# Global attentions of a four-level hybrid: one burst of values and denominators for eight chunks, and the second level's PSUM banks divided two and four instead of three and three

## The chip, the cores and the metric

The kernel runs as one program on 8 cores of one Trainium2 chip. Each core computes on its own and writes a part of the output; no core waits for another. The metric is the device time in microseconds of the slowest core. TensorE does the matrix products (and loads their weights), VectorE and ScalarE the work on their results, GpSimd some sums between buffers, SyncE issues transfers. PSUM, where matmuls write, has 8 banks of 512 fp32 values in each of 128 partitions; SBUF is the working memory.

## The reference

The input is (2, 64, 56, 56) in fp32: two batches of 3,136 tokens with 64 channels. Four levels follow one another: a windowed attention behind a group norm, a triplet of convolution gates, and then

```
t = t + _L2_attn_ref(_ln_t(t), ...)   # 8 heads of width 32, softmax over all 3,136 tokens; gated feed-forward
t = t + _L2_ffn_ref(_ln_t(t), ...)    # mixture of 8 experts, top 2
t = t + _L3_attn_ref(_ln_t(t), ...)   # 8 heads of width 8, softmax over all 3,136 tokens
t = t + _L3_ffn_ref(_ln_t(t), ...)    # mixture of 8 experts, top 2
```

Both attentions are global and of the plain kind: `softmax(q k^T * scale) v`, then a projection. The change touches these two alone.

## The kernel before

Four cores work on each batch. Each computes the second level's attention for all 3,136 queries of its batch, and the third level's attention for its own 784 queries. Both are built by one function, `attention` (line 1072), with `hd` 32 and 8.

**Steps and slots.** The keys are cut into 25 chunks (`NCH`) of 128, the last one padded. The queries are cut into blocks of `TB` = 448 (second level, 7 blocks) or 392 (third level, 2 blocks). A step is one head and one block: 56 steps in the second level, 16 in the third. A slot is one chunk of a step; slots are numbered through, n = 25 g + c. Each engine has a program of its own, written as a loop over the slots with the same numbering, and the engines meet by semaphores.

**In one slot** TensorE computes the scores of a chunk, transposed (keys on partitions, queries along the row), into one of `RING` = 3 banks of `psS` (`scores`, line 1340); ScalarE takes the exponential into one of `PROBS` = 16 buffers `prob` in SBUF (line 1432). TensorE waits before the scores of slot n until the exponential of slot n - 3 has released the bank.

**Maxima.** A row in the query matrix carries the negated maximum of each query, so that the exponential needs no bias. The maxima are computed ahead in a first pass: in each slot TensorE also issues the next of the `items`. An item is a product of queries and keys whose rows VectorE reduces to maxima (lines 1325 and 1462), or a part of the next head's projection, made of two matmuls (line 1312), whose upper part ScalarE copies (line 1410) and whose lower part VectorE takes (line 1455). Items share `M_BUFS` buffers of `GB` banks of `psM`: 3 of 1 in the second level, 2 of 2 in the third. There are 27 items a step in the second level. VectorE reduces the partial maxima of a block (line 1469), and SyncE copies them into the query matrix's row (line 1242), which is waited for by the scores of the step concerned.

**Values.** The products of exponentials and values are column-tiled: four matmuls with 32 columns of weights each go to four strips of one bank, `psO`, one strip for each of four chunks (`weigh`, line 1355). They are fp32 and appear as two instructions each, so a round is eight instructions. The 24 first chunks make `ROUNDS` = 6 rounds a step; round r is issued in slot 4 r + 3 + `LAG`, with `LAG` = 4. The 25th chunk is divided among the four strips by queries (`last_chunk`, line 1376), four matmuls over 112 queries (98 in the third level), in slot 24 + `LAG` = 28 of the step, that is, in the next step's fourth slot. ScalarE copies the bank to `O` in the same slot (line 1416).

**Denominators.** In the third level the values have a ninth column of ones, so the denominators come with the values. In the second level (`APART`) they have a bank of their own, `psD`: GpSimd adds the exponentials of two chunks (line 1233, 12 pairs a step, 8 buffers), and TensorE multiplies four such sums by ones in one round (`sum_weights`, line 1366). There are three rounds a step, in slots 13 and 21 and, with the last chunk, in slot 31, where ScalarE then copies the bank (`out`, line 1416).

**Banks of PSUM.** Second level: 3 for scores, 3 for items, 1 for values, 1 for denominators, all 8. Third level: 3, 4 and 1.

**The end of a head.** SyncE stores the four strips of each step and loads those of a whole head back rearranged (lines 1248 to 1277). VectorE adds the sides (line 1491), inverts the denominators (lines 1478 and 1480) and divides (line 1498), in slots fixed relative to the head's end (`T_ADD` and the like), between its maxima. In the second level this falls once in seven steps.

Of the kernel before, what the change touches and what calls it, by code (L numbers as in the profile page):

```python
# [24 lines left out]
NCH = -(-N // P)  # L25
# [954 lines left out]
def values_width(hd):  # L980

    return hd if hd == COL else hd + 1
# [86 lines left out]
SIDES = P // COL  # L1069


def attention(nc, core, name, hd, Tk, Tq, steps, parts, V, part, part_den, den_rec, normed):
# [13 lines left out]
    QC = P if NQ == N else NQ // 7  # L1086
    QW = -(-NQ // QC) * QC
    VN = values_width(hd)
    RING, PROBS, LAG = 3, 16, 4
    SUMS, DEN_LAG = 8, 6  # L1090
    O_RING = 3
    ROUNDS, PAIRS = NCH // SIDES, NCH // 2
    DENS = PAIRS // SIDES
    M_BUFS, GB = (3, 1) if APART else (2, 2)
    PIECE = hd * NQ // P
    DP = 112
    scale = float(hd) ** -0.5
# [51 lines left out]
    def at(lag):  # L1149
        out = {}  # L1150
        for g in range(STEPS):
            out.setdefault(NCH * g + lag, []).append(g)
        return out
    value_rounds = [at(SIDES * r + SIDES - 1 + LAG) for r in range(ROUNDS)]
    den_rounds = [at(2 * SIDES * r + 2 * SIDES - 1 + DEN_LAG) for r in range(DENS - 1)] if APART else []
    END, DEN_END = NCH - 1 + LAG, NCH + 6
    step_ends, copies = at(END), at(END)
    den_ends, stores = (at(DEN_END), at(DEN_END + 1)) if APART else ({}, at(END + 1))
    LAST_END = DEN_END if APART else END

    AFTER = NCH * steps + LAST_END + 1 - NCH
    T_LOAD, T_DEN, T_REC, T_REC_BACK, T_ADD, T_DIVIDE, T_NORMED = (AFTER + x for x in (1, 12, 13, 20, 15, 29, 30))
# [6 lines left out]
    with ExitStack() as ctx:  # L1169
# [130 lines left out]
        def _(pe):  # L1300
# [42 lines left out]
            def values(g, c):  # L1343
                first = (g // steps * NCH + c) * VN
                return V[:, first:first + COL]
# [36 lines left out]
            for n in range(SLOTS + LAST_END + 1 - NCH):  # L1382
                if n < SLOTS:
                    scores(n)
                    for m in items_at(n):
                        item(m)
                for r in range(ROUNDS):
                    for g in value_rounds[r].get(n, ()):
                        weigh(g, r)
                for r, rounds in enumerate(den_rounds):  # L1390
                    for g in rounds.get(n, ()):
                        sum_weights(g, r)
                for g in step_ends.get(n, ()):
                    last_chunk(g, psO, values(g, NCH - 1)).then_inc(weighed, 1)
                for g in den_ends.get(n, ()):
                    sum_weights(g, DENS - 1)
                    last_chunk(g, psD, tail_ones[:]).then_inc(den_summed, 1)

        @block.scalar
        def _(act):  # L1400
# [19 lines left out]
            for n in range(SLOTS + LAST_END + 1 - NCH):  # L1420
                if n < SLOTS:
                    act.wait_ge(s_ready, n + 1)
                    if n >= PROBS:

                        act.wait_ge(weighed, n - PROBS + 1)
                        if APART:
                            g, c = divmod(n - PROBS, NCH)
                            if c < NCH - 1:
                                act.wait_ge(paired, PAIRS * g + c // 2 + 1)
                            else:  # L1430
                                act.wait_ge(den_summed, (DENS + 1) * (g + 1))
                    act.activation(prob[:, n % PROBS, :], psS[:, n % RING, 0:TB], ACT.Exp, scale=scale).then_inc(exp_done, 1)  # L1432
                    for m in items_at(n):
                        take_upper(m)
                for g in copies.get(n, ()):
                    act.wait_ge(weighed, NCH * (g + 1))
                    out(g, psO, O, o_copied)
                for g in den_ends.get(n, ()):
                    act.wait_ge(den_summed, (DENS + 1) * (g + 1))
                    out(g, psD, D, d_copied)  # L1440

# [676 lines left out]
```

## Time and profile before

| | |
|---|---|
| median of 2 runs | 2704.54 us (2700.16 to 2708.91) |
| the profiled execution, whole | 2707.04 us |
| its span on the slowest core (core 0) | 2705.3 us |
| spans of the 8 cores | 2689.9 to 2705.3 us |
| granted TensorE clock, mean of each core | 0.897 to 0.901 |
| busy in the span: TensorE, VectorE, ScalarE, GpSimd | 86%, 64%, 55%, 32% |

The profile is of one execution, on the core that took longest. A span is the time from the core's first instruction to its last. The slots of the second level's attention run from about 708 to 1938 us of the span, those of the third level's from about 2326 to 2636 us. Matmuls are pipelined: the record of one lasts longer than the distance to the next one's start, so starts are what is to be compared, and a TensorE that is busy all the time can still wait between starts. A granted clock of 1.00 is 2.4 GHz and one of 0.50 is 1.2 GHz; values between them are means over a stretch.

### The profile page before, as it was taken

Reading aid. Unit: us, or ns where it says so; the run is one execution under the profiler, and the core shown is the slowest. Engines: PE = TensorE matmul, PEld = TensorE weight load, DVE = VectorE, ACT = ScalarE, POOL = GpSimd, SP = SyncE. Lnnn points to the kernel's source line nnn. Section 1 sums busy time; section 2 is a strip of 40 time slices with the busy share of each in tenths; the row PEclk is TensorE's granted clock in tenths of the full one; section 3 lists DMA queues with packets and bytes.
Section 4 is the critical chain, followed back from the end, with each engine's and each line's share of the span. In section 5 each row is a group of like instructions: output and inputs, shape, how many; then the busy total and the mean of one; then the engine's idle time right before and its main releaser. Section 6 shows DMA issues by size and latency. Waiting matters only on the chain. (4 is left out here: it accounts for less than half of the span.)

```text
span 2705.3 us, 47108 instructions; the slowest of 8 cores (2689.9 to 2705.3 us)
## 1 busy us (share of the span) xinstructions
PE 2334.8 (86%) x16365; PEld 1368.3 (51%) x16365; DVE 1743.9 (64%) x4106; ACT 1483.2 (55%) x3217; POOL 879.0 (32%) x807
## 2 busy tenths in 40 slices
PE   3588888746999999999999999999676996999994
PEld 1476676534555454545455454554245554555542
DVE  4576676553777878787777778677134553888752
ACT  4277776512466666666666666666412552466661
POOL 1110010000566666666666666666400000100000
PEclk9798998855799999999999999999875895799995
DMA  4110110013001001010100101010113002000001
GB/s 148 52 38 36 47 38 37 14 35 65 4 12 37 23 12 48 12 48 12 43 17 15 48 12 48 12 43 18 53 48 65 1 1 59 4 18 14 13 19 27
DMA packets 97831, 87.61 MB, mean 32 GB/s; under 512 B 65176, under 2 KB 87674, under 8 KB 96034
## 3 DMA queue, kind: packets, MB, share of 16 engines
q1 hardware_dynamic: 97594, 84.59, 11.2%
q8 instruction: 132, 2.16, 0.3%
q14 instruction: 105, 0.86, 0.1%
HBM read 46.35 MB, written 26.63 MB: 27 GB/s over the span
## 5 line engine op out<-in xcount | busy, mean ns | idle before, releaser
L1432 ACT ACTIVATE a_prob<-a_psS 128x448 f32<-128x448 f32 (+1 forms) x1800 | 873.6, 535 | 556.1 <-PE a_psS L1340 544.6
L1462 DVE TENSOR_REDUCE a_part_max<-a_psM 128x1 f32<-128x448 f32 (+1 forms) x1600 | 1004.6, 673 | 262.4 <-PE a_psM L1325 256.1
L1233 POOL TENSOR_TENSOR a_sums<-a_prob 128x448 f32<-128x448 f32 x672 | 765.7, 1145 | 477.5 <-ACT a_prob L1432 474.1
L1340 PE MATMUL a_psS<-a_QS,a_KS 128*128 128x448 f32 (+1 forms) x1800 | 704.1, 404 | 14.4 <-DMA a_QS<-a_neg 9.3
L1325 PE MATMUL a_psM<-a_KS,a_QS 96*128 96x448 f32 (+1 forms) x1792 | 645.7, 390 | 20.1 <-DVE a_part_max L1462 13.8
L1340 PEld LDWEIGHTS a_psS<-a_QS,a_KS 128*128 128x128 f32 x1800 | 335.3, 189 | 453.4 <-ACT a_prob L1432 381.3
L1355 PE MATMUL a_psO<-a_prob,a_V 128*32 128x448 f32 (+1 forms) x3456 | 406.3, 542 | 0.0
L1325 PEld LDWEIGHTS a_psM<-a_KS,a_QS 96*128 96x128 f32 (+1 forms) x1792 | 337.3, 191 | 102.7 <-DVE a_part_max L1462 71.8
L511 ACT ACTIVATE na_S<-na_S,na_low 112x280 f32<-112x280 f32 x448 | 224.1, 524 | 123.1 <-DVE na_low L543 121.0
L434 PE MATMUL na_psS<-na_KS,na_QS 128*112 128x280 f32 x448 | 179.5, 402 | 70.8 <-DMA na_KS<-scratch_na_qk 70.6
L445 PE MATMUL na_psT<-ident,na_S 112*100 112x112 f32 (+1 forms) x1344 | 217.3, 277 | 11.5 <-ACT na_probT L499 9.7
L445 PEld LDWEIGHTS na_psT<-ident,na_S 112*100 112x100 f32 (+1 forms) x1344 | 154.2, 133 | 26.9 <-issue 13.3
L1366 PE MATMUL a_psD<-a_sums,a_ones 128*32 128x448 f32 x1344 | 161.1, 551 | 0.0
L964 POOL MEMSET m_Taug<- 1x3136 f32 (+1 forms) x2 | 3.5, 1725 | 400.1 <-POOLq L95 400.1
L434 PEld LDWEIGHTS na_psS<-na_KS,na_QS 128*112 128x112 f32 x448 | 85.9, 192 | 92.6 <-DMA na_KS<-scratch_na_qk 74.2
L1355 PEld LDWEIGHTS a_psO<-a_prob,a_V 128*32 128x32 f32 x3456 | 68.1, 108 | 121.1 <-issue 83.4
L543 DVE CUSTOM_DVE_ANT_0 na_S<-na_psS,T 112x280 f32<-112x280 f32 x224 | 96.3, 445 | 42.0 <-issue 41.1
L543 DVE CUSTOM_DVE_ANT_0 na_S<-na_psS,R 112x280 f32<-112x280 f32 x224 | 96.5, 444 | 40.7 <-issue 39.2
L1895 DVE TENSOR_TENSOR m_hidden<-m_gelu,m_pw 128x392 f32<-128x392 f32 x136 | 70.8, 560 | 65.3 <-PE m_pw L1784 52.1
L1455 DVE TENSOR_TENSOR a_KS<-a_psM,a_KS 32x448 fp32r<-32x448 f32 x112 | 67.9, 616 | 67.8 <-ACT a_KS L1410 66.6
L1831 ACT ACTIVATE m_gelu<-m_pu,m_b1s 128x392 f32<-128x392 f32 x136 | 73.4, 585 | 69.5 <-PE m_pu L1777 69.2
L499 ACT ACTIVATE na_probT<-na_psT 100x336 f32<-100x336 f32 x252 | 109.6, 435 | 0.6 <-PE na_psT L445 0.6
(273 smaller groups left out, 2132.8 us busy)
## 6 DMA issues: line engine op xcount, KB each, us to landing
scratch_a_part<-a_O SPq DMA_DIRECT2D x56, 224.0 KB
a_sides<-scratch_a_part SPq DMA_DIRECT2D x8, 1568.0 KB, 7.0
scratch_na_qk<-np_parts SPq DMA_DIRECT2D x14, 448.0 KB, 2.7
na_QS<-scratch_na_qk SPq DMA_DIRECT2D x32, 196.0 KB
na_KS<-scratch_na_qk SPq DMA_DIRECT2D x32, 196.0 KB
scratch_a_den<-a_D SPq DMA_DIRECT2D x224, 1.8 KB
a_QS<-a_neg SPq DMA_DIRECT2D x200, 0.5 KB, 2.0
a_rec<-scratch_a_rec SPq DMA_DIRECT2D x8, 392.0 KB
```

The source lines that it names most:

```text
L434: pe.matmul(psS[0:QT, s % BANKS, 0:KT], QS[b][:, QT * t:QT * t + QT], k[:, FIRST_Y[ty]:FIRST_Y[ty] + KY, FIRST_X[tx]:FIRST_X[tx] + KX], st ...
L445: mm = pe.transpose(psT[0:KX * r, s % BANKS, QT * n:QT * n + QT], S[:, s % RING, VR * n:VR * n + KX * r], core.ident[0:QT, 0:QT])
L499: return act.activation(out, in_, ACT.Copy)
L511: act.activation(S[:, s % RING, :], S[:, s % RING, :], ACT.Exp, scale=-1.0, bias=low[:, s % RING:s % RING + 1]).then_inc(exp_done, 1)
L543: dve.tensor_tensor_reduce(S[:, s % RING, :], psS[0:QT, s % BANKS, 0:KT], bias[hp % 2][:, place_of(*divmod(t, TILES_X)), :], 1.0, 3.0e38, ...
L1233: pool.tensor_tensor(sums[:, k % SUMS, :], prob[:, n % PROBS, :], prob[:, (n + 1) % PROBS, :], ALU.add).then_inc(paired, 1)
L1325: mm = pe.matmul(psM[0:QC, bank + i, 0:KB], QS[u % 2][SPLIT_ROWS, QC * c:QC * (c + 1)], KS[u % 2][SPLIT_ROWS, KB * kb:KB * (kb + 1)], star ...
L1340: pe.matmul(psS[:, n % RING, 0:TB], KS[u % 2][:, P * c:P * (c + 1)], QS[u % 2][:, TB * s:TB * (s + 1)], start=True, stop=True).then_inc(s_ ...
L1355: mm = pe.matmul(psO[COL * i:COL * (i + 1), 0:TB], values(g, c), prob[:, (NCH * g + c) % PROBS, :], start=(r == 0), stop=False, skip_group ...
L1366: mm = pe.matmul(psD[COL * i:COL * (i + 1), 0:TB], ones[:], sums[:, (PAIRS * g + SIDES * r + i) % SUMS, :], start=(r == 0), stop=False, sk ...
L1432: act.activation(prob[:, n % PROBS, :], psS[:, n % RING, 0:TB], ACT.Exp, scale=scale).then_inc(exp_done, 1)
L1462: dve.tensor_reduce(part_max[0:QC, seg[0] % 2, at:at + len(pairs)], psM[0:QC, bank:bank + len(pairs), 0:KB], AX.X, ALU.max).then_inc(item_ ...
```

## The change

The rounds of values and denominators are no longer issued one by one. Two rounds of values (`GROUP` = 2, eight chunks) and, in the second level, the round of denominators that belongs to the same eight chunks are issued right behind one another, in slots 13, 21 and 30 of a step. The last group of a step also has the last chunk of the values and of the denominators. For this the lag is 6 slots and there are 20 buffers of exponentials instead of 16. ScalarE copies the values in slot 30 and the denominators in slot 31; SyncE stores behind slot 32 in both levels, which was 32 and 29. The second level has two banks for scores, was three, and four for items, was three; the third level keeps its banks.

```diff
-    RING, PROBS, LAG = 3, 16, 4
-    SUMS, DEN_LAG = 8, 6
+    RING, PROBS, LAG = (2, 20, 6) if values_width(hd) == hd else (3, 20, 6)
+    SUMS, GROUP = 8, 2
...
-    M_BUFS, GB = (3, 1) if APART else (2, 2)
+    M_BUFS, GB = (4, 1) if APART else (2, 2)
...
-    value_rounds = [at(SIDES * r + SIDES - 1 + LAG) for r in range(ROUNDS)]
-    den_rounds = [at(2 * SIDES * r + 2 * SIDES - 1 + DEN_LAG) for r in range(DENS - 1)] if APART else []
-    END, DEN_END = NCH - 1 + LAG, NCH + 6
-    step_ends, copies = at(END), at(END)
-    den_ends, stores = (at(DEN_END), at(DEN_END + 1)) if APART else ({}, at(END + 1))
-    LAST_END = DEN_END if APART else END
+    END = NCH - 1 + LAG
+    groups = [range(f, f + GROUP) for f in range(0, ROUNDS, GROUP)]
+    group_starts = [at(GROUP * SIDES * (k + 1) - 1 + LAG) for k in range(len(groups) - 1)] + [at(END)]
+    o_copies, d_copies, stores = at(END), at(END + 1) if APART else {}, at(END + 2)
+    LAST_END = END + 1
...
-                for r in range(ROUNDS):
-                    for g in value_rounds[r].get(n, ()):
-                        weigh(g, r)
-                for r, rounds in enumerate(den_rounds):
-                    for g in rounds.get(n, ()):
-                        sum_weights(g, r)
-                for g in step_ends.get(n, ()):
-                    last_chunk(g, psO, values(g, NCH - 1)).then_inc(weighed, 1)
-                for g in den_ends.get(n, ()):
-                    sum_weights(g, DENS - 1)
-                    last_chunk(g, psD, tail_ones[:]).then_inc(den_summed, 1)
+                for k, rounds in enumerate(groups):
+                    for g in group_starts[k].get(n, ()):
+                        for r in rounds:
+                            weigh(g, r)
+                        ends = k == len(groups) - 1
+                        if ends:
+                            last_chunk(g, psO, values(g, NCH - 1)).then_inc(weighed, 1)
+                        if APART:
+                            sum_weights(g, k)
+                            if ends:
+                                last_chunk(g, psD, tail_ones[:]).then_inc(den_summed, 1)
...
-                for g in copies.get(n, ()):
+                for g in o_copies.get(n, ()):
                     act.wait_ge(weighed, NCH * (g + 1))
                     out(g, psO, O, o_copied)
-                for g in den_ends.get(n, ()):
+                for g in d_copies.get(n, ()):
```

## Rows read from the trace of the kernel before

**Rows 1.** Windows: stretches of second and third attention; columns name busy us (instructions).

```profile
core 0: us, PE busy (x) PEld busy (x) DVE busy (x) ACT busy (x) POOL busy (x), PEclk, DMA share, GB/s
1000.00:1200.00 200.00, 197.21 (x1277) 99.66 (x1273) 151.62 (x266) 125.10 (x260) 122.70 (x109) 1.00 0.11 34
2400.00:2500.00 100.00, 95.25 (x586) 54.69 (x584) 81.50 (x113) 68.51 (x157) 0.00 (x0) 1.00 0.08 16
```

**Rows 2.** Grouped lines, 800 to 1800 us: count, busy us, mean ns, idle before.

```profile
L1462 DVE TENSOR_REDUCE a_part_max<-a_psM 128x1 f32<-128x448 f32 x1129 | 644.3, 617 | 182.9 <-PE a_psM L1325 178.6
L1432 ACT ACTIVATE a_prob<-a_psS 128x448 f32<-128x448 f32 x1128 | 559.9, 545 | 340.8 <-PE a_psS L1340 335.3
```

**Rows 3.** Timeline of TensorE, second attention: start us, us, then the operation.

```profile
1103.03 0.37 PE L1340 MATMUL a_psS<-a_QS,a_KS 128*128 128x448 f32 x1
1103.24 0.37 PE L1325 MATMUL a_psM<-a_KS,a_QS 96*128 96x448 f32 x1
1103.54 0.96 PE L1355 MATMUL a_psO<-a_prob,a_V 128*32 128x448 f32 x8
1104.43 0.47 PE L1340 MATMUL a_psS<-a_QS,a_KS 128*128 128x448 f32 x1
1104.74 0.56 PE L1312 MATMUL a_psM<-a_Tk,a_parts 128*128 128x448 f32 x2
...
1111.70 0.38 PE L1376 MATMUL a_psD<-a_prob,a_tail_ones 128*32 128x112 f32 x8
1112.00 0.47 PE L1340 MATMUL a_psS<-a_QS,a_KS 128*128 128x448 f32 x1
```

**Rows 4.** Timeline of ScalarE, the same stretch.

```profile
1104.94 0.54 ACT L1432 ACTIVATE a_prob<-a_psS 128x448 f32<-128x448 f32 x1 [0.94 <-PE a_psS L1340]
...
1110.07 1.41 ACT L1432 ACTIVATE a_prob<-a_psS 128x448 f32<-128x448 f32 x3
```

**Rows 5.** Timeline of TensorE in the last step of the second attention.

```profile
1930.61 0.88 PE L1340 MATMUL a_psS<-a_QS,a_KS 128*128 128x448 f32 x3
1931.72 0.47 PE L1340 MATMUL a_psS<-a_QS,a_KS 128*128 128x448 f32 x1 [0.23 <-ACT a_prob L1432]
...
1936.39 0.96 PE L1355 MATMUL a_psO<-a_prob,a_V 128*32 128x448 f32 x8
1937.17 0.37 PE L1376 MATMUL a_psO<-a_prob,a_V 128*32 128x112 f32 x8
1937.36 0.94 PE L1366 MATMUL a_psD<-a_sums,a_ones 128*32 128x448 f32 x8
```

**Rows 6.** Timeline of ScalarE: copies of the values, one a step.

```profile
864.00 0.54 ACT L1416 ACTIVATE a_O<-a_psO 128x448 f32<-128x448 f32 x1
887.25 0.55 ACT L1416 ACTIVATE a_O<-a_psO 128x448 f32<-128x448 f32 x1
...
1019.44 0.54 ACT L1416 ACTIVATE a_O<-a_psO 128x448 f32<-128x448 f32 x1
...
1922.26 0.54 ACT L1416 ACTIVATE a_O<-a_psO 128x448 f32<-128x448 f32 x1
...
1937.61 0.54 ACT L1416 ACTIVATE a_O<-a_psO 128x448 f32<-128x448 f32 x1 [0.57 <-PE a_psO L1376]
```

**Rows 7.** VectorE's timeline, and a window of its work on the combined sides.

```profile
877.72 1.44 DVE L1478 TENSOR_TENSOR a_den<-a_den 112x28 f32<-112x28 f32 x3
...
1105.94 0.62 DVE L1455 TENSOR_TENSOR a_QS<-a_psM,a_QS 32x448 fp32r<-32x448 f32 x1 [1.56 <-ACT a_QS L1410]
...
876.00:898.00 22.00, 6.45 (x4) 1.00 0.14 49
```

**Rows 8.** Timeline of TensorE in the third attention.

```profile
2449.42 0.87 PE L1355 MATMUL a_psO<-a_prob,a_V 128*32 128x392 f32 x8
2450.22 0.45 PE L1340 MATMUL a_psS<-a_QS,a_KS 128*128 128x392 f32 x1
```

**Rows 9.** Windows: windowed attention, and first maxima of the third; columns as in rows 1.

```profile
410.00:480.00 70.00, 58.80 (x735) 49.20 (x734) 44.39 (x252) 48.13 (x117) 6.33 (x9) 0.85 0.09 34
2310.00:2320.00 10.00, 9.25 (x19) 4.03 (x18) 9.08 (x10) 0.00 (x0) 0.02 (x1) 0.50 0.01 2
```

## The prediction

> **What bounds the kernel now.** I read the windows first. In a stretch of the second level's attention TensorE is busy 197 of 200 us at a granted clock of 1.00, VectorE 152, ScalarE 125, GpSimd 123 [rows 1]. So TensorE sets the pace and three engines follow it; the share of each says how much room a faster TensorE has: VectorE a quarter, the other two over a third. The grouped lines give the work of one step (25 chunks of keys for 448 queries): 1,128 exponentials in 1,000 us are 45.1 steps of 22.2 us, and hold 644 us of maxima, 14.3 a step [rows 2]. Then the order on TensorE: in quick succession a matmul starts every 0.21 us; a burst of four column-tiled matmuls (eight instructions) starts 0.30 after the matmul ahead of it, the next score follows 0.89 later, and the one after that 0.31 later [rows 3]. So one burst costs 0.30 + 0.89 + 0.31 less two ordinary starts of 0.21, 1.09 us. Where two bursts are adjacent, as at the very end of the stage, the second starts 0.78 after the first, and one over 112 queries adds 0.19 [rows 5]. A change of shape costs 0.31 us.
>
> **The change, part by part, per step of the second level.**
>
> *Fewer bursts.* Now there are six rounds of values, the last chunk, two rounds of denominators and one more with its last chunk: ten places where TensorE changes shape. Afterwards there are three. Seven times 0.31 is 2.2 us of TensorE time less. The columns stay the same.
>
> *Two banks for scores.* This is the part that decides. A score waits until the exponential two before it is done (three before it now). The loop of one bank is read from the trace: a score's start to its exponential 0.51 us [rows 3, 4], the exponential 0.54 to 0.55 alone [rows 4], hand-back about 0.05 (the rest of the sum that the tail shows, below), sum 1.11. The trace shows the same sum with three banks, where no maxima are left: three scores start together at 1930.61 and the fourth, held by ScalarE, at 1931.72, 1.11 later [rows 5]. With three banks that is 0.37 a chunk, under the 0.41 that TensorE takes for a score and a maximum, and hidden. With two it is 0.555 a chunk, and not hidden: TensorE, ScalarE and VectorE stand idle in turns.
>
> One cycle of eight chunks, t being the start of the first score behind a burst: the scores start at t, 0.51, 1.11, 1.62, 2.22, 2.73, 3.33, 3.84. The maximum behind the eighth starts 0.31 later, the burst 0.30 after that [rows 3], and the burst of three rounds lasts 0.78 + 0.78 + 0.89 = 2.45 to the next score. Together 6.90 us. The third cycle has nine chunks (4.44 us to its last score) and the long burst: 0.78 + 0.78 + 0.19 + 0.78 and 0.30 from the last small one to the next score [rows 3, 5], 2.83. Together 7.88. Sum of the three: 21.7.
>
> *What ScalarE does between.* Exponentials in a queue take 0.43 each (three in 1.41) [rows 4]. Two upper parts of a projection and the copy of the denominators, 0.43 each, come between exponentials in a loop that has only 0.25 us of room in two chunks; going through the starts with one inserted, the last score of the cycle comes 0.2 to 0.35 later. Three of them: 0.75. The copy of the values waits for a count that the long burst reaches in its middle, and is hidden under its rest. Step: 22.4 us.
>
> *Maxima with four banks.* During a burst VectorE uses up what lies ready. From the last maximum ahead of a burst to the first behind it are 0.30 + 2.45 + 0.31 us; with up to four items of 0.57 (14.3 us for 25) in reserve it idles about 0.9 us per burst even then. It has the room: 16.8 busy (152 of 200 us [rows 1], 9.0 steps), up to 1.5 of waits for ScalarE in the projections (one of 1.56 is shown [rows 7]) and 2.9 of idle time are 21.1, under 22.4. The fourth bank takes away the short stops behind projections, and I cost it at nothing more, since scores, not maxima, set the pace; if the cover of the score loop went, it would be worth those 0.1 to 0.2 us a step.
>
> *Head ends.* Seven steps now take 155.4 us, 22.2 on average, the one with the combination of a head's sides 23.25 [rows 6]. That is VectorE, which combines the sides between maxima. I carry 2.5 us per head for it afterwards: the combination and division take 6.45 us and the denominators 1.44 [rows 7], 7.9 in all, of which a seventh, 1.1, is in the 21.1; two such steps need 2 x 20.0 + 7.9 = 47.9 against 2 x 22.4, 3.1 us more, less a little that the fourth bank takes up. Lower bound 0, upper 5. So seven steps: 7 x 22.4 + 2.5 = 159.3, which is 3.9 more than now; over 48 steps +27. The six steps near the end that have no such work take what TensorE's starts add up to (54 of 0.21, eight bursts of 1.09, the last chunks about 1.8), 21.8, and later 22.4: +4.
>
> *The last steps,* without maxima, take 15.35 (one is shown, [rows 6]) to 17; the score loop keeps them near 21.4. About 1.3 such steps: +6. Behind the last score the same matmuls remain: 0.
>
> *The longer lag, 20 buffers of weights, stores a slot-count later* cost nothing: a chunk is weighed six slots behind its exponential and its buffer is wanted again seven slots after that, over 3 us both; GpSimd has 13.6 us of sums [rows 1] in 22.4. SP's stores come behind the same slot in the second level, three slots later in the third, where the ring of three outputs has two steps of room.
>
> *Third level.* It keeps three score banks and two buffers of two maxima. Four of seven shape changes per step go: at the same 0.31 (its burst is followed by a score after 0.80 [rows 8], where the second level has 0.89) that is 1.2 us x 16 steps = 20 us if TensorE alone bound it. But VectorE is busy 81.5% and TensorE 95% there [rows 1], with only two buffers under a burst of 0.80 + 0.68 us (0.78 by 392/448). I take 8; bounds 0 and 20.
>
> **Sum** against the profiled 2707.0 us: +27 + 4 + 6 - 8 = +29; against the median of 2704.5 that is 2733. The profiled execution lies 2.5 us above the median, so the two agree.
>
> **A rule against the cover.** The windows show the clock at 1.00 through both attentions [rows 1], but 0.85 in the windowed attention, where TensorE stops for ScalarE and transfers, and 0.50 in a stretch where it runs four matmuls and then waits for VectorE, though busy 9.25 of 10 us [rows 9]. The new loop also has a short stop in every chunk. The Trainium skill ("TensorE: Matmul & The Clock Gate", A second HAM failure mode: psum-queue depth-cycling) says that short idle times between groups that cycle through PSUM banks can make the clock swing between its two levels. I keep the 1.00 that the attentions' own rows show, since the stops here are tenths of a microsecond; by that rule the sum would be the last rival's.
>
> **Rivals.**
>
> *TensorE stays the bound.* The score loop is covered, perhaps because hand-backs are quicker than the 1.11 says. Then 56 x 2.2 + 20 us go: 2563. For it: the 197 of 200 us. Against it: the 1.11 us, seen at work in the tail. Chance 0.08. The Trainium skill ("TensorEngine Tiling (Array Packing)", Key Properties) says that a change of tiling mode drains the engine; by that alone this would be the result, and the 0.31 us agrees with it.
>
> *The score loop without its additions.* The copies fall into bursts and the fourth maximum bank hides the head ends: 21.6 a step, 56 x -0.6 + 6 - 12 = -40: 2665, at best 2645. Chance 0.15.
>
> *It cancels out* within 10 us: 0.05.
>
> *VectorE becomes the bound, and it gets slower by over 2%.* Place: the maxima behind a burst. VectorE begins its eight or nine items 0.7 us after the first score and stands behind a projection's wait and a head's adds (four operations in 6.45 us [rows 7]); TensorE, in order, holds its next score for a maximum bank, and with two score banks each such stop falls on the step in full. Point: from 23.3 a step, today's worst step [rows 6], in all 56: +1.1 x 56 + 6 - 8 = +60: 2765, up to 2785. Against it: 21.1 is under 22.4. Chance 0.17.
>
> *The clock falls.* At a mean of 0.92, half way from the windowed attention's 0.85 [rows 9] to 1.00, one sixth of the time is at half speed; a step wholly at it doubles 8.2 us of bursts and adds 4 us to the loop: a sixth of 12 is +2 a step, 2733 + 112 = 2845. Chance 0.05.
>
> **How the numbers follow.** The forecast has 0.50, its own range 2712 to 2757. A measurement of this kernel tells about 2% from no change, so the borders are 2650 and 2759. Faster: 0.08 and half of the second rival, 0.15. Slower: three quarters of VectorE's case, the clock's, and 0.02 of the forecast's upper edge, 0.20. Same: 0.65. The range leaves out the first rival, the clock and the outer part of the second and fourth: 2660 to 2783.
>
> **What would show it.** In the trace after, three burst places a step; inside them 0.78 us from round to round; between them scores 0.5 to 0.6 apart, started when ScalarE releases them (now they never are in this stretch); VectorE's share down to 73% or less, its waits for TensorE longer; clock 1.00; steps of 22.4 with one or two of 24; the last steps over 21; third-level steps shorter by 0.3 to 0.6. Scores less than 0.5 apart would refute the loop, a clock under 1.00 or many stops of the maxima for VectorE the rest.

## The result

| | before | after |
|---|---|---|
| median of the runs on one chip | 2710.29 us | 2726.05 us |
| the profiled execution, whole | 2707.04 us | 2724.98 us |
| its span on the slowest core | 2705.3 us (core 0) | 2723.2 us (core 7) |

The changed kernel takes 1.0051 [1.0035, 1.0067] of the time of the kernel before: about 14 us more, a small loss that is measured clearly. Here and below a ratio compares runs of one chip, and its brackets are the 95% interval. In some executions the cores of one die show a lower granted clock and take some per cent longer; the medians of this table contain them, the ratios leave them out.

The shares of busy time over the span (TensorE 86%, VectorE 63%, ScalarE 55%, GpSimd 32%) hardly tell the two kernels apart; neither do the windows of the two attentions (core 7, columns as in [rows 1]):

```profile
1000.00:1200.00 200.00, 195.58 (x1275) 99.87 (x1274) 147.12 (x264) 126.34 (x258) 123.77 (x108) 1.00 0.12 35
2400.00:2500.00 100.00, 94.00 (x578) 56.42 (x577) 81.95 (x117) 65.63 (x154) 0.00 (x0) 1.00 0.07 15
```

A TensorE that is "busy" 195.6 of 200 us still waits between starts. What it waits for stands in the table of waits (800 to 1800 us: total us, times, longest; PEld is the loading of a matmul's weights), here the changed kernel's and below it one line of the kernel before:

```profile
DVE a_part_max L1461 <- PE a_psM L1324: 206.5, 143, 2.3
PEld a_psS L1339 <- ACT a_prob L1431: 180.9, 507, 1.0
...
PEld a_psM L1324 <- DVE a_part_max L1461: 10.9, 37, 0.7
```

```profile
PEld a_psS L1340 <- ACT a_prob L1432: 264.7, 367, 0.7
```

507 scores waited for ScalarE and only 37 maxima for VectorE. The sums alone prove nothing, as the kernel before has more of this wait in total, in 367 places. There most of it lies behind bursts: the weights of the next score wait while the matmuls of the burst still run, and no score starts late for it (0.89 us behind the start of the burst, [rows 3]). In the changed kernel the waits for ScalarE lie between the scores, where they hold starts. That is on TensorE's timeline, one cycle of eight chunks between two bursts:

```profile
1144.63 0.47 PE L1339 MATMUL a_psS<-a_QS,a_KS 128*128 128x448 f32 x1
1144.94 0.37 PE L1324 MATMUL a_psM<-a_KS,a_QS 96*128 96x448 f32 x1
1145.14 0.36 PE L1339 MATMUL a_psS<-a_QS,a_KS 128*128 128x448 f32 x1
...
1145.73 0.47 PE L1339 MATMUL a_psS<-a_QS,a_KS 128*128 128x448 f32 x1
...
1146.24 0.40 PE L1339 MATMUL a_psS<-a_QS,a_KS 128*128 128x448 f32 x1
...
1148.47 0.39 PE L1339 MATMUL a_psS<-a_QS,a_KS 128*128 128x448 f32 x1
...
1148.98 0.96 PE L1354 MATMUL a_psO<-a_prob,a_V 128*32 128x448 f32 x8
```

Scores start 0, 0.51, 1.10, 1.61 ... 3.84 us after the first. The eight exponentials beside them take 4.30 us, where eight in a queue would take about 3.6 (an estimate from the three in 1.41 us of [rows 4]):

```profile
1145.14 4.30 ACT L1431 ACTIVATE a_prob<-a_psS 128x448 f32<-128x448 f32 x8 [2.23 <-PE a_psS L1339]
```

To put the difference somewhere, I take from each profiled execution three medians over its eight cores: the second attention from its first exponential to its last copy of values; inside it the cycle of seven steps, one head, between copies of values; and the third attention, bounded in the same way.

| us | second attention | cycle of 7 | third attention |
|---|---|---|---|
| before | 1229.9 | 155.4 | 310.2 |
| after | 1248.0 | 156.6 | 305.4 |

So +18 in the second level, -5 in the third. The sum, +13, is nearly the measured loss of 14; what lies outside the two stages adds nothing that stands out from its own variation between cores.

### The profile page after: what moved, and what is told of

The parts are those of the page before. It is cut to its first block and busy times, and to the rows that moved or that the text cites. A ratio compares the mean times of both kernels' runs of the same rounds, so it can differ in the third digit from the quotient of the medians.

```text
span 2723.2 us, 47100 instructions; the slowest of 8 cores (2699.6 to 2723.2 us)
## 1 busy us (share of the span) xinstructions
PE 2331.6 (86%) x16365; PEld 1386.0 (51%) x16365; DVE 1723.2 (63%) x4106; ACT 1491.3 (55%) x3217; POOL 882.6 (32%) x807
## 5 line engine op out<-in xcount | busy, mean ns | idle before, releaser
L1461 DVE TENSOR_REDUCE a_part_max<-a_psM 128x1 f32<-128x448 f32 (+1 forms) x1600 | 986.9, 673 | 289.1 <-PE a_psM L1324 284.2
L1431 ACT ACTIVATE a_prob<-a_psS 128x448 f32<-128x448 f32 (+1 forms) x1800 | 884.7, 536 | 499.2 <-PE a_psS L1339 440.1
L1339 PE MATMUL a_psS<-a_QS,a_KS 128*128 128x448 f32 (+1 forms) x1800 | 726.9, 418 | 37.7 <-ACT a_prob L1431 25.5
L1354 PE MATMUL a_psO<-a_prob,a_V 128*32 128x448 f32 (+1 forms) x3456 | 362.7, 537 | 0.0
L1354 PEld LDWEIGHTS a_psO<-a_prob,a_V 128*32 128x32 f32 x3456 | 90.4, 109 | 166.1 <-issue 104.8
```

Source lines behind the costliest of these rows:

```text
L1339: pe.matmul(psS[:, n % RING, 0:TB], KS[u % 2][:, P * c:P * (c + 1)], QS[u % 2][:, TB * s:TB * (s + 1)], start=True, stop=True).then_inc(s_ ...
L1354: mm = pe.matmul(psO[COL * i:COL * (i + 1), 0:TB], values(g, c), prob[:, (NCH * g + c) % PROBS, :], start=(r == 0), stop=False, skip_group ...
L1461: dve.tensor_reduce(part_max[0:QC, seg[0] % 2, at:at + len(pairs)], psM[0:QC, bank:bank + len(pairs), 0:KB], AX.X, ALU.max).then_inc(item_ ...
```

## Experiments

Each is the changed kernel with other numbers in one of three places: banks (`RING` for scores, `M_BUFS` for items), the slots of the bursts (V a round of values, D one of denominators, L the last chunk, T its denominators), and the slots in which VectorE works at the end of a head. All three profile columns are medians over eight cores, as above. The first four rows were on one chip, the next four on a second, the last three on a third.

| | bursts a step | banks, scores and items | second attention | cycle | third | ratio to before |
|---|---|---|---|---|---|---|
| e1_bursts_33 | 3 | 3, 3 | 1249.1 | 158.2 | 305.8 | 1.0051 [1.0032, 1.0071] |
| e2_banks_24 | 10 | 2, 4 | 1263.9 | 159.1 | 310.7 | 1.0123 [1.0093, 1.0153] |
| e5_two_three | 3 | 2, 3 | 1281.8 | 161.4 | 305.6 | none, see there |
| e6_pairs_33 | 6 | 3, 3 | 1213.0 | 153.5 | 305.8 | 0.9917 [0.9893, 0.9941] |
| e3_nine_banks | 3 | 3, 4 | 1166.9 | 146.9 | 305.6 | 0.9731 [0.9685, 0.9777] |
| e4_third_only | 10 | 3, 3 | 1229.2 | 155.4 | 305.4 | 0.9977 [0.9956, 0.9998] |
| e7_pairs_spread | 6 | 3, 3 | 1212.8 | 153.3 | 305.8 | 0.9916 [0.9883, 0.9949] |
| e8_after_spread | 3 | 2, 4 | 1260.4 | 158.1 | 305.8 | 1.0080 [1.0054, 1.0106] |
| e9_pairs_den | 6 | 3, 3 | 1202.7 | 151.7 | 305.7 | 0.9880 [0.9848, 0.9911] |
| e10_after_den | 3 | 2, 4 | 1268.9 | 159.1 | 305.5 | 1.0134 [1.0103, 1.0164] |
| e11_before_den | 10 | 3, 3 | 1234.6 | 155.7 | 305.3 | 0.9999 [0.9975, 1.0022] |

### The two halves of the change: the bursts alone, the banks alone

```diff
 e1_bursts_33
-    RING, M_BUFS = 2, 4
+    RING, M_BUFS = 3, 3
```

> The changed kernel with three banks for scores and three for maxima in the second level, as before; only the bursts are new. Theory A (the two score banks alone eat the gain): TensorE's starts add up to 54 x 0.205 + 2.59 + 2.59 + 2.97 = 19.2 us a step, so about 20 us and 100 us less than before. Theory B (behind bursts of this length maxima need the fourth bank too): from the last maximum ahead of a burst to the first behind it are 3.0 us, three buffers cover 1.7, so VectorE idles 4.3 us a step and needs 16.8 + 1.4 + 4.3 = 22.5 us: about the time before, within 20 us, with scores 0.4 apart and TensorE waiting for VectorE. I expect B.

Three bursts with the old banks take as long as the change, 1249.1 us against 1248.0, but for another reason, the one that was expected. The waits of its core 0:

```profile
DVE a_part_max L1459 <- PE a_psM L1322: 212.4, 116, 2.4
PEld a_psM L1322 <- DVE a_part_max L1459: 138.3, 470, 1.8
```

and the timeline of its TensorE:

```profile
1140.18 0.36 PE L1337 MATMUL a_psS<-a_QS,a_KS 128*128 128x448 f32 x1
...
1140.65 0.37 PE L1337 MATMUL a_psS<-a_QS,a_KS 128*128 128x448 f32 x1
...
1141.18 0.36 PE L1337 MATMUL a_psS<-a_QS,a_KS 128*128 128x448 f32 x1
1141.62 0.47 PE L1322 MATMUL a_psM<-a_KS,a_QS 96*128 96x448 f32 x1
```

Behind the burst scores first start 0.41 apart; then the banks for items are full and a pair comes every 0.5 us or more, when VectorE gives one back. VectorE idles through each burst (up to 2.4 us) because three items hold less work than the burst lasts, and then TensorE waits 470 times for it. The shape changes that are saved come back as this wait. A smaller part is the clock: up to the last steps of the stage it falls 2 to 4 times on every core of e1, where the changed kernel has one such fall or none; what the falls cost was not separated.

```diff
 e2_banks_24: second level; the third level as before
-    bursts (13, "V0 V1 D0"), (21, "V2 V3 D1"), (30, "V4 V5 L D2 T")
+    bursts (7, "V0"), (11, "V1"), (13, "D0"), (15, "V2"), (19, "V3"),
+           (21, "D1"), (23, "V4"), (27, "V5"), (28, "L"), (31, "D2 T")
```

> The kernel before in both levels, with only the second level's banks changed to two for scores and four for maxima. Theory A: behind each of its ten short bursts stand one to four scores; with the loop of 1.11 us per two scores the four-score stretches take 1.62 instead of 1.33 and the three-score ones 1.11 instead of 0.92: +1.1 us a step, less 0.2 for the fourth maximum bank, +0.9 x 56 = +50 us, slower by about 1.9%. Theory B (maxima are what matters): the fourth bank takes away the stops of a head's end, -0.3 to -0.6 us a step, 15 to 30 us less than before.

Two score banks and four for items, with the old ten bursts, cost 34 us in the second attention. The loop is the same, 1.11 us for two scores, here behind a single round of values:

```profile
1105.72 0.47 PE L1337 MATMUL a_psS<-a_QS,a_KS 128*128 128x448 f32 x1
...
1106.83 0.47 PE L1337 MATMUL a_psS<-a_QS,a_KS 128*128 128x448 f32 x1
...
1107.35 0.38 PE L1337 MATMUL a_psS<-a_QS,a_KS 128*128 128x448 f32 x1
```

A stretch of four scores takes as long as expected (1.63 us from the first to the last). That the loss is 34 us and not 50 goes at least in part to the fourth bank for items: core 0 of e2 has no wait of TensorE for VectorE's maxima in 800 to 1800 us, where the kernel before has 31.4 us of it in 97 places, 0.7 us a step. The expectation had put 0.2 a step for this bank.

### How much each bank is worth

```diff
 e5_two_three
-    RING, M_BUFS = 2, 4
+    RING, M_BUFS = 2, 3
 e3_nine_banks
-    RING, M_BUFS = 2, 4
+    RING, M_BUFS = 3, 4
+    psD = psO
```

> The changed kernel with two banks for scores and three for maxima, one bank unused. It prices the fourth maximum bank while the score loop is there. Theory A: the score loop sets 22.35 us a step and VectorE with three buffers needs 22.5: 0 to +0.5 us a step, 0 to 28 us above the changed kernel. Theory B: all stops fall on the step, over +1 us, over 56 us above it.

> The changed kernel with three banks for scores and four for maxima in the second level, which is one bank too many: the denominators are written into the values' bank, so values and denominators of the second level are mixed, and ScalarE copies both behind the whole burst. All work and all instructions stay. It shows what the bursts bring when neither bank count is cut. TensorE's starts give 19.2 us a step; VectorE with four buffers idles 0.7, 0.7 and 1.1 us: 16.8 + 1.4 + 2.5 = 20.7. Theory A+B (each of the two pools is short by one bank): 21.0 us a step, the second attention 50 to 70 us shorter than before. Rival (long bursts bring nothing by themselves): within 15 us of before.

e3 would need nine banks. It puts the denominators into the bank of the values, with a wait on either side so that the two take turns, and its second level's values and denominators are mixed up; the work and its order are those of the change. e5 has too few runs for an interval; its profiled run, the fastest, took 2757.72 us whole, where the fastest of the kernel before on that chip took 2709.78. With the change and e1 they make a square, all four with three bursts (second attention, us):

| | 3 banks for items | 4 |
|---|---|---|
| 2 for scores | 1281.8 | 1248.0 |
| 3 for scores | 1249.1 | 1166.9 |

One bank more of one kind alone gives 33 or 34 us, and the second one gives 81 or 82 more. With both pools long enough the stage is 63 us shorter than before and the kernel 2.7% faster. The expectation for e5 was a loss of at most 28 over the change; it is 34. The waits of e3 (core 2) show that neither pool is at its limit all the time, although VectorE is still waited for:

```profile
PEld a_psM L1322 <- DVE a_part_max L1463: 55.5, 182, 1.5
...
PEld a_psS L1337 <- ACT a_prob L1431: 30.9, 66, 0.8
```

The wait for ScalarE that was 180.9 us in the change is 30.9 us here. How much of the 63 us the fourth bank alone would give with ten bursts was not run; the kernel before waits 31.4 us for items in 1000 us of the stage (core 0), a rough bound for it. Up to the last steps the clock falls up to 3 times a core in e3 and e5 and up to 4 times in e1, so the square contains some of that too.

### Six bursts, and the ends of heads

```diff
 e6_pairs_33
-    RING, M_BUFS = 2, 4
-    bursts (13, "V0 V1 D0"), (21, "V2 V3 D1"), (30, "V4 V5 L D2 T")
+    RING, M_BUFS = 3, 3
+    bursts (9, "V0"), (13, "V1 D0"), (17, "V2"), (21, "V3 D1"), (25, "V4"),
+           (30, "V5 L D2 T")
```

> Three and three banks; the third level as in the changed kernel. In the second level six bursts in place of ten and of three: values alone in slots 9, 17, 25, values with denominators in 13 and 21, the last values, last chunks and last denominators in 30. TensorE saves four of ten shape changes: 20.3 us of starts a step. VectorE idles 0.55 us at two bursts and 0.9 at the last: 16.8 + 1.4 + 2.0 = 20.2 us. Both theories that name banks expect 20.9 us a step with today's stops at a head's end, 1.3 x 56 + 5 = 75 us less than before, about 2635. A theory by which longer bursts themselves cost (the clock, or memory ports) expects no gain.

If e1 loses because a burst outlasts three items, bursts of at most two rounds must win with the old banks. They do: 1213.0, 17 us under the kernel before, but not the 75 that were expected. The shortest steps take 20.5 us, as calculated, but the cycle of seven takes 153.5 and not 143.5. Where the rest lies is read from the distances between ScalarE's copies of values, one a step (us, medians over heads and cores). The first column is the step with the denominators of a head's end, the second the one behind it; the other five have no work of a head's end (from e7 on they have the division):

| | with denominators | the next | the other five, mean (range) |
|---|---|---|---|
| before | 23.3 | 22.3 | 22.0 (21.5 to 22.8) |
| after | 22.7 | 22.7 | 22.2 (21.8 to 22.6) |
| e6_pairs_33 | 25.1 | 21.9 | 21.2 (20.5 to 21.8) |
| e7_pairs_spread | 24.3 | 23.2 | 21.3 (20.5 to 22.0) |
| e8_after_spread | 22.7 | 24.0 | 22.3 (21.8 to 22.9) |
| e9_pairs_den | 20.9 | 25.2 | 21.2 (20.5 to 21.8) |
| e10_after_den | 22.6 | 25.8 | 22.2 (21.7 to 22.6) |
| e11_before_den | 21.9 | 24.2 | 22.0 (21.5 to 22.8) |

The other five differ among themselves because the 14 parts of the next head's projection are not spread evenly: two or three fall into each of five steps, one and none into the two shortest. So of the 10 us that a cycle of e6 takes over seven of its shortest steps only 4.6 belong to the head's end (25.1 + 21.9 less two steps of 21.2), and about 5 to the projections. In the kernel before it is 1.5 of 4.4. TensorE's timeline on core 0 at such a place, and VectorE's beside it:

```profile
1029.09 0.37 PE L1337 MATMUL a_psS<-a_QS,a_KS 128*128 128x448 f32 x1
1031.02 0.47 PE L1322 MATMUL a_psM<-a_KS,a_QS 96*128 96x448 f32 x1 [1.57 <-DVE a_part_max L1459]
1031.42 1.47 PE L1352 MATMUL a_psO<-a_prob,a_V 128*32 128x448 f32 x8
...
1035.06 0.50 PE L1337 MATMUL a_psS<-a_QS,a_KS 128*128 128x448 f32 x1
```

```profile
1028.58 1.85 DVE L1488 TENSOR_TENSOR a_whole<-a_whole,a_sides 128x784 f32<-128x784 f32 x1
```

VectorE adds two sides for 1.85 us, TensorE finds no bank for its next item for 1.57 us, and the burst behind it takes 3.64 us to the next score. The same burst one step later takes 2.02:

```profile
1054.90 0.96 PE L1352 MATMUL a_psO<-a_prob,a_V 128*32 128x448 f32 x8
...
1056.92 0.47 PE L1337 MATMUL a_psS<-a_QS,a_KS 128*128 128x448 f32 x1
```

The window says why:

```profile
1030.00:1037.00 7.00, 5.97 (x41) 3.04 (x41) 3.84 (x7) 2.06 (x6) 2.52 (x2) 0.76 0.09 33
```

A granted clock of 0.76 is a mix of the two levels, 1.2 and 2.4 GHz, right behind the stop. The Trainium skill ("TensorE: Matmul & The Clock Gate", A second HAM failure mode: psum-queue depth-cycling) says that short idle times between groups that cycle through PSUM banks can make the clock swing between its two levels. The row shows such a fall behind one stop of 1.57 us; the changed kernel's loop, which cycles through two banks with stops of tenths of a microsecond, holds 1.00 in the window of 1000 to 1200 us above.

```diff
 e7_pairs_spread = e6, e8_after_spread = the change, both with
-    ADD_SLOTS = 4
+    ADD_SLOTS = 12 if APART else 4
-    T_DIVIDE, T_NORMED = AFTER + 29, AFTER + 30
+    T_DIVIDE, T_NORMED = AFTER + 51, AFTER + 52
```

> The kernel of the six bursts with three and three banks, with one addition in the second level: VectorE's three additions of a head's sides stand 12 slots apart instead of 4, and the division 51 slots behind instead of 29. Clean steps there take 20.5 us, but a cycle of seven takes 153.5 instead of 143.5; the ten come where a head's sides are combined, where TensorE waits for maxima and the clock falls for 3.4 us. Theory C (VectorE's cluster of work at a head's end is what is left): 4 to 8 us less per head, 30 to 55 us less in all than the six bursts, no falls of the clock at head ends. Rival (the falls come from the long bursts, or the stops from the first maxima of the next head): less than 15 us.

> The changed kernel with the same spreading of a head's work in the second level. Its clean step is 21.7 us, so a cycle of seven would be 152; it takes 156.5. Theory A (the score loop sets the pace, VectorE has room once its work is spread): 153.5 a cycle, 15 to 25 us less than the changed kernel, still no faster than before by 1%. Rival (the stops belong to the projections and not to the head's end): under 7 us.

In both the main expectation missed. With the sides' adds twelve slots apart instead of four, e7 is where e6 was (1212.8), and e8 is 12 us slower than the change instead of faster. The table above has it by steps: adds that leave the step of the denominators make the next ones longer (e7 -0.8 and +1.3, e8 0.0 and +1.3). Distance between the adds is not what was missing. The expectation had also put all 10 us at the head's end, where only 4.6 are. e7's VectorE on core 0 shows what did not move:

```profile
1015.70 2.28 DVE L1475 TENSOR_TENSOR a_den<-a_den 112x28 f32<-112x28 f32 x3
1018.01 0.33 DVE L1477 RECIPROCAL a_den<-a_den 112x28 f32<-112x28 f32 x1
```

Three adds of denominators and their reciprocal are one block of 2.6 us without a maximum between. The next kernels take this block apart.

```diff
 e9_pairs_den = e6, e10_after_den = the change, e11_before_den = e4, all with
-    ADD_SLOTS = 4
+    ADD_SLOTS, DEN_SLOTS = (8, 3) if APART else (4, 0)
...
-                for u in head_at(n, T_DEN):
-                    invert(u)
+                for c in range(1, SIDES + 1):
+                    for u in head_at(n, T_DEN + DEN_SLOTS * (c - 1)):
+                        invert(u, c)
```

(`invert(u, c)` issues the c-th of the four instructions; the division comes in slots 49 and 50.)

> The six bursts with three and three banks. In the second level the three additions and the inversion of a head's denominators no longer follow one another at once (2.3 + 0.3 us of VectorE): they stand three slots apart, from the slot where they stood together; the sides' additions stand 8 slots apart behind them, the division last. Spreading the sides' additions alone changed nothing: the stop came at the denominators, between two bursts, and the clock's fall 1 us behind it. Theory D (the cover of three maximum buffers, 1.7 us, breaks at the denominators' 2.6 us): no fall of the clock at head ends, a cycle of seven steps 147 to 150 us against 153.3, 25 to 45 us less than the six bursts in all. Rival E (any piece of a head's work stops TensorE there, since VectorE has no time left between bursts): over 152.

> The changed kernel (two and four banks, three bursts) with the same spreading of the denominators' and the sides' work. Spreading the sides alone made its cycle 158.1, from 156.6. Theory D expects 154 to 156 here, where four buffers cover 2.3 us; rival E 157 to 159. In either case it stays slower than the kernel before by 0 to 0.5%, since its clean step of 21.7 us is set by the score loop.

> The second level as before with the same spreading, the third level as changed. Its bursts are short, so VectorE idles little: theory D expects a cycle of 153 to 154.5 against 155.4, 8 to 15 us less; rival E expects no change beyond the 5 us of the third level.

e9 gains 10 us more in the stage (1202.7). Its cycle, 151.7, lies between 150 and 152, where neither expectation put it. The step of the denominators falls from 25.1 to 20.9 us, less than the mean of the other five; but the next one, into which the adds of sides have moved, rises from 21.9 to 25.2. So the head's end still costs 3.7 us, now through the adds. What e9 does settle is the clock: counted over the eight cores up to the last steps of the stage, e6 and e7 have 3 to 6 falls per core, e9 has none, and the kernel before one, on one core. On core 0 the window over its denominators is

```profile
1020.00:1030.00 10.00, 9.93 (x80) 5.54 (x71) 7.31 (x16) 5.58 (x13) 5.72 (x6) 1.00 0.06 19
```

e9 is the fastest kernel that computes the whole: 0.988 [0.9848, 0.9911] of the time before, median 2677.84 us. The quotient of this ratio and the change's is 0.983.

The same edit makes the change slower (e10, +21 us in the stage; the cycle is 159.1, where one theory had 154 to 156 and the other 157 to 159). With the old bursts it costs 5 us in the stage (e11), about what the third level gains, and the ratio is 0.9999; a gain of 8 to 15 us had been the one expectation. So the edit is not good in itself, and the table shows both sides of it. What it takes out of the step of the denominators depends on what stood there: 4.2 us in e6, 1.4 in the kernel before, 0.1 in the change. What it adds to the next step is a few us in all three: 3.3, 1.9 and 3.1. In the change there was little to win in that step (22.7 us against 22.2 in the mean of the other five), presumably because four banks for items cover the block better. Why the adds cost more in the next step than where they stood is **open**. That step has three parts of a projection, the other two, and in e10 VectorE stands long at one of them, a place that holds TensorE's scores too:

```profile
1039.28 0.62 DVE L1452 TENSOR_TENSOR a_KS<-a_psM,a_KS 32x448 fp32r<-32x448 f32 x1 [2.45 <-ACT a_KS L1407]
```

but e9 has a wait of 2.22 us at its own, and no run moves the adds away from the projection alone.

### The third level alone

```diff
 e4_third_only
 second level as before: RING, PROBS, M_BUFS = 3, 16, 3 and ten bursts
 third level as in the change: bursts (13, "V0 V1"), (21, "V2 V3"), (30, "V4 V5 L")
```

> The second level as before, the third level as changed. Expected: second attention 1230 us as before, third attention 305 us against 310, so 5 us or 0.2% less in all. If the third level's gain came from anything in the second, it would be gone.

The second attention is the old one to the microsecond (1229.2 and 1229.9), the third the new one (305.4), the ratio 0.9977 [0.9956, 0.9998]. So the two levels' effects simply add. But most of the 4.8 us does not come from fewer shape changes. In the third level scores wait for the row of maxima, which SyncE copies into the query matrix; TensorE's waits for that transfer on core 0 (2330 to 2640 us; total us, times, longest), first the kernel before, then e4:

```profile
PE a_psS L1340 <- DMA a_QS<-a_neg: 7.8, 9, 2.2
```

```profile
PE a_psS L1337 <- DMA a_QS<-a_neg: 3.5, 8, 0.9
```

On every core they are 3.4 to 4.7 us shorter in e4. The longest one of the kernel before is at the same step on all eight cores, and the clock falls right behind it:

```profile
2545.36 0.97 PE L1340 MATMUL a_psS<-a_QS,a_KS 128*128 128x392 f32 x2 [2.17 <-DMA a_QS<-a_neg]
...
2547.33 1.53 PE L1355 MATMUL a_psO<-a_prob,a_V 128*32 128x392 f32 x8
2548.79 0.46 PE L1340 MATMUL a_psS<-a_QS,a_KS 128*128 128x392 f32 x1
```

```profile
2540.00:2546.00 6.00, 3.83 (x21) 2.25 (x20) 4.15 (x8) 2.27 (x5) 0.00 (x0) 0.95 0.09 10
```

TensorE stands for 2.17 us, the clock leaves 1.00 in the window that ends behind this stop, and the burst after it takes 1.46 us to the next score instead of 0.80 ([rows 8]). Together they make this step 2.8 us longer than others of its kind (23.6 against 20.8 on core 0); e4 has neither. That leaves at most about 1 us for the four changes of shape less per step. Why the row is waited for less is not shown. VectorE, busy 81.95 of 100 us (81.50 before, [rows 1]), is the likeliest to have taken what the shape changes would have given; no run changes it in this level.

## The prediction, step by step

**The direction and the mechanism held, the size came out half.** Forecast were +29 us; about 14 came. The likeliest case was the right one of the six: TensorE is held by ScalarE through two score banks (starts 0.51 and 0.60 us apart, 507 waits). The second level has all of the miss and more: +37 was put there, +18 came.

**Fewer bursts, 0.31 us each.** Right. Inside a burst one round follows the other after 0.78 us, as in [rows 5]. The long one begins with sixteen matmuls of values; between the lines shown stand the two last chunks:

```profile
1111.94 1.71 PE L1354 MATMUL a_psO<-a_prob,a_V 128*32 128x448 f32 x16
...
1113.66 0.94 PE L1365 MATMUL a_psD<-a_sums,a_ones 128*32 128x448 f32 x8
...
1114.71 0.47 PE L1339 MATMUL a_psS<-a_QS,a_KS 128*128 128x448 f32 x1
```

**The loop of 1.11 us.** Right to a hundredth: forecast starts 0, 0.51, 1.11, 1.62, 2.22, 2.73, 3.33, 3.84, measured 0, 0.51, 1.10, 1.61, 2.21, 2.73, 3.32, 3.84.

**The step of 22.4 us.** Nearly right: the five steps of a cycle without a head's end take 22.2 on average. Two errors in it offset each other in part. The way without additions was put at 21.7 and is about 21.35: the bursts last 2.40, 2.39 and 2.77 us to the next score where 2.45, 2.45 and 2.83 were put, and from the last score to a burst it is mostly under the 0.61 that was put (0.51 in the cycle shown above). The insertions, put at 0.75, cost about 0.85. The step without any part of a projection has only the copy of the denominators and takes 21.74; so that copy costs 0.39, and the projections 0.47 more in the mean. A part of a projection alone in a cycle of eight chunks moves the burst by 0.43 us: it comes 4.78 us after the first score here, against 4.35 at 1144.63.

```profile
1122.33 0.47 PE L1339 MATMUL a_psS<-a_QS,a_KS 128*128 128x448 f32 x1
...
1124.85 0.56 PE L1311 MATMUL a_psM<-a_Tk,a_parts 128*128 128x448 f32 x2
...
1127.11 1.33 PE L1354 MATMUL a_psO<-a_prob,a_V 128*32 128x448 f32 x12
```

The rival "the loop without its additions" was thus not true, except in the one step of seven that has no part of a projection.

**Head ends, 2.5 us.** Too big. ScalarE's copies of values, which answer to [rows 6], give the steps and the cycle, 156.39 us on core 7:

```profile
1001.98 0.54 ACT L1415 ACTIVATE a_O<-a_psO 128x448 f32<-128x448 f32 x1 [1.52 <-PE a_psO L1375]
1023.71 0.54 ACT L1415 ACTIVATE a_O<-a_psO 128x448 f32<-128x448 f32 x1 [1.52 <-PE a_psO L1375]
1046.37 0.55 ACT L1415 ACTIVATE a_O<-a_psO 128x448 f32<-128x448 f32 x1 [1.61 <-PE a_psO L1375]
1069.11 0.55 ACT L1415 ACTIVATE a_O<-a_psO 128x448 f32<-128x448 f32 x1 [1.53 <-PE a_psO L1375]
...
1158.37 0.54 ACT L1415 ACTIVATE a_O<-a_psO 128x448 f32<-128x448 f32 x1 [1.52 <-PE a_psO L1375]
```

The first step shown, 21.73 us, is the one without a part of a projection; the next two, 22.66 and 22.74, have the head's end. They are 1.0 us together over two steps of 22.2. The same count on the kernel before gives 1.5, and 4.6 in e6, so the term does depend on the bursts and banks; it was worked out from what VectorE has to do, which overstated it here. The two errors, -0.2 x 7 and -1.5, are within rounding the 2.7 us between 156.6 and the 159.3 of the forecast: +1.2 us a cycle instead of +3.9, +8 over 48 steps instead of +27. This is where the forecast missed.

**Maxima with four banks "at nothing more".** Wrong, also for the case without its cover. With two score banks the fourth bank is worth 34 us (e5). Without the score loop it was put at 0.1 to 0.2 us a step; there it is worth 82 us (e1 to e3), 1.5 a step. That three banks don't cover a burst of 2.4 us wasn't asked at all, as the change doesn't have that combination; yet it is what decides whether the bursts alone would have gained. They would not (e1).

**Six steps near the end:** about +1, not +4: those without a part of a projection take 21.75 us, 0.2 more than before. **Last steps:** +6 as forecast, on core 0 17.1 to 21.1 and 15.3 to 17.8 us, though the sum had put 21.4 for the last one too. On some cores more is added: the clock falls there. Windows of core 6, the changed kernel's:

```profile
1930.00:1940.00 10.00, 8.78 (x52) 3.28 (x48) 0.00 (x0) 4.89 (x10) 4.26 (x5) 0.67 0.06 24
1940.00:1950.00 10.00, 9.19 (x44) 2.88 (x40) 0.00 (x0) 4.04 (x8) 4.76 (x5) 0.67 0.00 1
```

and the kernel before in the same steps of the same core:

```profile
1925.00:1935.00 10.00, 9.77 (x73) 3.10 (x69) 0.00 (x0) 6.70 (x14) 8.66 (x8) 1.00 0.00 1
```

That is a small form of the rival "the clock falls", which stood at 0.05 for the whole stage; 0 to 4 falls per core, most of them in the last steps, and none in the window of 1000 to 1200 us. Its place was not foreseen.

**Third level, -8.** Measured -4.8, within the bounds of 0 and 20. But about 4 us of it are shorter waits for the row of maxima and the fall of the clock behind one of them, which the term did not contain; what it was made of, fewer shape changes, shows as 1 us at most. That the sign and the order came out is in part luck.

**What would have shown it.** VectorE's share in the window is 73.6%, where 73 or less was named; the clock is 1.00; the third level's steps are 0.3 us shorter in the mean. In the second level steps of 21.7 to 22.7 came where 22.4 was named, and none of 24.

## What to carry over

In this kernel a pool of banks between two engines has to meet two demands. The loop time of a bank over the number of banks has to stay under the producer's pace of 0.41 us (1.11 / 3 does, 1.11 / 2 does not). And the number times the consumer's 0.57 us should cover the longest stretch that brings nothing new (three banks, 1.7 us, don't cover a burst of 2.4; four, 2.3, nearly do). Long bursts spend the second and a moved bank the first, so here each missing bank took the other's gain, and shorter bursts with the old banks (0.992, and 0.988 with VectorE's block taken apart) beat long ones with a bank moved (1.005). What a periodic disturbance costs is read against steps that are otherwise alike: the shortest step of a cycle may lack other work too, here the projections. And a wait in the table of a pipelined engine counts only if a start is late.

## What the runs showed that was not expected

- The clock falls behind a single stop of TensorE of 1.57 us in a stage that otherwise holds 1.00 (0.76 over 7 us, a burst of 3.64 us instead of 2.02). On some cores it also falls in steps without maxima, where each stop is only 0.2 to 0.4 us but there is one for every score or two (0.67 over 20 us on core 6; on core 0 the same steps stay at 1.00). The same short stops between scores with maxima among them leave it at 1.00.
- The same add of two sides on VectorE takes 1.85 us (e6, 1028.58) or 0.96 (e6, 1032.49). What makes the difference is a sum of exponentials on GpSimd that is still running when the add starts. GpSimd's sums beside these two adds, and the second add:

```profile
1028.45 1.15 POOL L1230 TENSOR_TENSOR a_sums<-a_prob 128x448 f32<-128x448 f32 x1 [3.85 <-ACT a_prob L1429]
...
1031.39 1.13 POOL L1230 TENSOR_TENSOR a_sums<-a_prob 128x448 f32<-128x448 f32 x1
```

```profile
1032.49 0.96 DVE L1488 TENSOR_TENSOR a_whole<-a_whole,a_sides 128x784 f32<-128x784 f32 x1
```

The first add starts 1.02 us before its sum ends at 1029.60, and ends 0.83 us behind that; the second starts when 0.03 us of a sum are left. Over the eight cores of e6 the 152 adds that start beside a running sum end 0.83 to 0.93 us behind its end, and the 40 others take 0.91 to 0.98 us each. So how long the work of a head's end takes depends on where GpSimd stands; no run moves GpSimd's sums.
- Two banks that are worth 33 and 34 us one by one are worth 115 together.
